# A GRU-and-attention kernel: the division of the attention heads in turned 32 by 32 blocks, and another order in the prologue

**Profile.** The page is one execution under the profiler, slowest core; times in us unless marked ns, Lnnn a source line. Parts: engine busy times, 40 slices in busy tenths (PEclk is TensorE's granted clock), DMA queues, the critical chain, the costliest instruction groups (busy, mean ns, idle before and its releaser), DMA issues.

```text
span 2703.5 us, 159498 instructions
## 1 busy us (share of the span) xinstructions
PE 2537.0 (94%) x69506; PEld 1991.7 (74%) x69506; DVE 1943.2 (72%) x7034; ACT 1078.8 (40%) x3639; POOL 1228.1 (45%) x3026
## 2 busy tenths in 40 slices
PE   5688797878999999999999999999999999999999
PEld 2334343537888788888888888888888888888888
DVE  3767677665666877777787778777777777878622
ACT  5374727263333333333333333333333333333333
POOL 1535333133332555455545545554554555455454
PEclk9799999899999999999999999999999999999999
DMA  4100000001111333233333323333332333333254
GB/s 170 56 3 18 3 17 3 2 2 43 49 51 51 94 97 96 84 105 94 92 99 94 92 86 107 92 100 93 92 99 86 99 96 94 91 87 90 84 152 134
DMA packets 144747, 209.40 MB, mean 77 GB/s; under 512 B 16432, under 2 KB 86320, under 8 KB 143664
## 3 DMA queue, kind: packets, MB, share of 16 engines
q1 hardware_dynamic: 142896, 195.01, 24.0%
q10 hardware_dynamic: 1152, 4.19, 0.4%
HBM read 185.51 MB, written 13.63 MB: 74 GB/s over the span
## 4 chain that ended last, share of the span: by engine, by line
PE 71%; DVE 3%; POOL 1%; issue 1%; ACT 1%; DMA 0%; DVEq 0%; POOLq 0%; ACTq 0%
PE ps L1216 27%; PE ps L1251 25%; PE ps L1266 12%; PE ps L1228 6%; PE ps L1240 2%; POOL hidf L908 1%; DVE turn_n L1097 0%; DVE fresh L1110 0%; DVE turn L1100 0%; DVE hcur L1115 0%; DVE hcur L1112 0%; DVE npre L1103 0%; ACT cand L1004 0%; POOL hid L920 0%; DVE h L1113 0%
## 5 line engine op out<-in xcount | busy, mean ns | idle before, releaser
L1216 PE MATMUL ps<-whh,hcur 128*32 128x128 f16 x49152 | 792.2, 220 | 24.0 <-DVE hcur L1115 12.0
L1216 PEld LDWEIGHTS ps<-whh,hcur 128*32 128x32 f16 x49152 | 694.5, 97 | 147.4 <-DVE hcur L1115 119.3
L1251 PE MATMUL ps<-hb,w 128*128 128x256 f16 x6400 | 781.8, 273 | 0.1
L1251 PEld LDWEIGHTS ps<-hb,w 128*128 128x128 bf16 x6400 | 602.9, 98 | 95.4 <-DMA w<-in_w 0.4
L900 POOL COPY hb<-hcur 128x32 f16<-128x32 f16 x512 | 169.6, 331 | 665.3 <-DVE hcur L1115 665.3
L997 ACT ACTIVATE r<-ur 128x16 f32<-128x16 f32 x512 | 110.6, 216 | 826.6 <-DVE ur L1091 826.6
L1266 PE MATMUL ps<-hid,w 128*128 128x256 f16 x3200 | 428.3, 273 | 2.2 <-POOL hid L920 1.8
L1266 PEld LDWEIGHTS ps<-hid,w 128*128 128x128 bf16 x3200 | 312.3, 98 | 39.8 <-issue 3.0
L908 POOL TENSOR_TENSOR hidf<-up 128x256 f32<-128x256 f32 x400 | 291.8, 729 | 97.8 <-POOL hid L920 51.0
L920 POOL TENSOR_TENSOR hid<-hidf,hid 128x256 f16<-128x256 f32 x400 | 269.0, 672 | 62.2 <-ACT hid L993 62.2
L1088 DVE STREAM_TRANSPOSE turn<-ps 128x128 f32<-128x128 f32 x512 | 161.8, 316 | 179.5 <-PE ps L1216 170.4
(11 more groups left out here) (155 smaller groups left out, 3222.5 us busy)
## 6 DMA issues: line engine op xcount, KB each, us to landing
w<-in_w SPq DMA_DIRECT2D x400, 256.0 KB, 2.7
w<-in_w SPq DMA_DIRECT2D x400, 128.0 KB, 2.7
gi_scratch<-gis SPq DMA_DIRECT2D x72, 128.0 KB, 1.7
spare<-gi_scratch SPq DMA_DIRECT2D x36, 128.0 KB, 2.8
gi<-gi_scratch SPq DMA_DIRECT2D x36, 128.0 KB, 2.7
x2T<-in_xT SPq DMA_DIRECT2D x4, 1024.0 KB, 7.1
out<-xo ACTq DMA_DIRECT2D x8, 512.0 KB, 4.3
stage<-in_W_hh SPq DMA_DIRECT2D x1, 3072.0 KB, 10.8
```

Source lines behind the costliest of these rows:

```text
L1216: mm = pe.matmul(ps[j * COLS:(j + 1) * COLS, bank, 0:P], hcur[:, k], whh[:, s, k, at:at + P], start=(k + s == 0), stop=(k == KT - 1 and s ...
L1251: mm = pe.matmul(ps[:, UB[u], w * TOK:(w + 1) * TOK], w13[:, u, w, k], hb[:, f % 2, s, k].rearrange("p b t -> p (b t)"), start=(w + k + s ...
```

**Timings so far.**

| | us |
|---|---|
| time, median of 3 | 2704.85 |
| profiled execution, its own time | 2705.32 |
| its span in the profile | 2703.5 |
| PE busy | 2537.0 (94%) |
| DVE busy | 1943.2 (72%) |
| ACT busy | 1078.8 (40%) |
| POOL busy | 1228.1 (45%) |

**Reference program.**

```python
# x: (4, 512, 512), cond: (4, 512); all weights float32 or bfloat16
u = grid_sample_1d(x, cond)                    # interpolation, done as a product with a "hat" matrix
q, k, v = (bitlinear(u, w) for w in (wq, wk, wv))   # sign(w) times mean(|w|); 32 heads of 16, 8 of k and v
scores = einsum('bskgd,btkd->bkgst', q, k) / sqrt(16)
probs = softmax(where(causal, scores, -inf))
out = einsum('bkgst,btkd->bskgd', probs, v)
x = x + bitlinear(out, wo)
h = scan(gru_cell, cond, x)                    # 512 steps, W_hh 512 x 1536
x = x + moe_ffn(h)                             # 16 experts of 352 and a shared one of 704, top 2
```

**Modification.** Three things. The division: VectorE turns each 32 by 32 block of the tile, so that a head's denominator is one element in 32 of a row; it takes the reciprocal of 16 elements of each partition instead of 512, multiplies 256, makes the high and the low float16 halves itself and turns them back into `pairO`. GpSimd has no part in it any more, and TensorE's banks come free after the first turn (`pv_read`). The prologue: ScalarE loads its function table with a small activation first, VectorE makes the high half of x of batch 0, the hat of batch 1 is made between the interpolation's copies, and its halves stand between the values' copies and the queries. The weight sums, the one matmul over them and the scales stand ahead of the score phase of batch 0 instead of within it, and the quota of batch 0 is 4, 5, 6, 7 from the first tile on.

```diff
@@ -81,7 +81,7 @@
         pairO = sb("pairO", [P, QT, S], F16)
         kq = sb("kq", [P, 2, 2, 2, S], F16)
         qd = sb("qd", [P, 2, S], F16)
-        od = qd
+        share = sb("share", [P, ST * 4], F32)
         qq = sb("qq", [P, 2, QT, S], F16)
         va = sb("va", [P, 2, ST, NKV, 2 * HD], F32)
         mx = sb("mx", [P, ST, QT * 4], F32)
@@ -92,14 +92,16 @@
         pairX = spare[:, 4 * S:8 * S].bitcast(F16).rearrange("p (w k s) -> p w k s", w=2, k=KT)
         gi0 = spare[:, 0:M3 * B * TB].rearrange("p (m b t) -> p m b t", m=M3, b=B)
         x2s = pairU[:].rearrange("p w k s -> p (w k s)")[:, 0:2 * KT * B * TB].rearrange("p (w k b t) -> p w k b t", w=2, k=KT, b=B)
-        den, num, on = dist[:, 0], dist[:, 1], dist[:, 2:4]
+        turned_out = dist[:, 0].rearrange("p (i r) -> p i r", r=32)
+        scaled = dist[:, 1, 0:S // 2].rearrange("p (i r) -> p i r", r=HD)
+        halves = dist[:, 2, 0:S // 2].bitcast(F16).rearrange("p (i w r) -> p i w r", w=2, r=HD)
         parts = stage[:, 4 * S:].rearrange("p (n s) -> p n s", n=8)
         prob = stage[:, 4 * S:].rearrange("p (g j s) -> p g j s", g=2, j=4)
         st_wq, st_wk, st_wv = stage[:, 0:8 * S], stage[:, 8 * S:10 * S], stage[:, 10 * S:11 * S]
         st_wo = x2T[:, :, 2:4, :].rearrange("p k b s -> p k (b s)")
         st_wih = stage[:, 0:KT * D].rearrange("p (k m) -> p k m", k=KT)
 
-        const_in, grid_in, h_in = sem("const_in"), sem("grid_in"), sem("h_in")
+        cst_in, const_in, grid_in, h_in = sem("cst_in"), sem("const_in"), sem("grid_in"), sem("h_in")
         x_in = [sem("x_in%d" % b) for b in range(B)]
         wk_in, wv_in, wq_in, wo_in, wih_in, whh_in = (
             sem("wk_in"), sem("wv_in"), sem("wq_in"), sem("wo_in"), sem("wih_in"), sem("whh_in"))
@@ -116,13 +118,13 @@
         u_cp, k_cp, q_cp, o_cp = sem("u_cp"), sem("k_cp"), sem("q_cp"), sem("o_cp")
         s_full, max_done, exp_done, pv_done = sem("s_full"), sem("max_done"), sem("exp_done"), sem("pv_done")
         nm_done, nm_turned, nmT_done = sem("nm_done"), sem("nm_turned"), sem("nmT_done")
-        dve_step, on_done, od_done, on_split = sem("dve_step"), sem("on_done"), sem("od_done"), sem("on_split")
+        dve_step, pv_read, on_split, primed = sem("dve_step"), sem("pv_read"), sem("on_split"), sem("primed")
         o_done, x2_done, x2s_hi, x2s_lo = sem("o_done"), sem("x2_done"), sem("x2s_hi"), sem("x2s_lo")
         g_done, gi_done = sem("g_done"), sem("gi_done")
 
         NG = QT * ST
         NP = 2 * NG
-        QUOTA = ([0, 0, 0, 1, 0, 0, 0, 9] + [4, 6, 8, 10] * 6, [4, 6, 7, 9] * 8, [4, 6, 7, 9] * 8,
+        QUOTA = ([4, 5, 6, 7] * 8, [4, 6, 7, 9] * 8, [4, 6, 7, 9] * 8,
                  [0] * 6 + [8] * 4 + [0] * 3 + [10] * 19)
         block = ctx.enter_context(nc.Block())
 
@@ -147,7 +149,7 @@
                 sp.dma_start(x2T[:, :, b, :], a["xT"][b].rearrange("(k p) s -> p k s", p=P)).then_inc(x_in[b], 16)
 
             load_grid(0)
-            sp.dma_start(cst[:], a["cst"]).then_inc(const_in, 16)
+            sp.dma_start(cst[:], a["cst"]).then_inc(cst_in, 16)
             load_x(0)
             sp.dma_start(st_wk, a["wk"].rearrange("p k n -> p (k n)")).then_inc(wk_in, 16)
             sp.dma_start(st_wv, a["wv"].rearrange("p k n -> p (k n)")).then_inc(wv_in, 16)
@@ -247,12 +249,6 @@
                     for k in range(KT):
                         nc.gpsimd.tensor_tensor(x2s[:, 1, k, 0:B - 1], x2T[:, k, 0:B - 1, 0:TB], x2s[:, 0, k, 0:B - 1],
                                                 ALU.subtract).then_inc(x2s_lo, 1)
-                need(pool, o_done, b * KT)
-                for t in range(QT):
-                    pool.wait_ge(on_done, b * QT + t + 1)
-                    nc.gpsimd.tensor_scalar(od[:, t % 2], on[:, t % 2], cst[:, 5:6], None, ALU.mult).then_inc(od_done, 1)
-                    pool.wait_ge(od_done, b * QT + t + 1)
-                    nc.gpsimd.tensor_tensor(pairO[:, t], on[:, t % 2], od[:, t % 2], ALU.add).then_inc(on_split, 1)
 
         @block.scalar
         def _(act):
@@ -284,6 +280,7 @@
                 for n in range(KT):
                     act.wait_ge(u_done, b * KT + n + 1)
                     nc.scalar.copy(pairU[:, 0, n], ps[:, 6 + n % 2, :]).then_inc(u_hi, 1)
+                    hat_part(b + 1, n)
 
             def next_hat(b, k):
                 if b < B and k < KT:
@@ -342,15 +339,6 @@
                     act.wait_ge(q_done, b * QT + n + 1)
                     need(act, q_out, b * QT + n - 1)
                     nc.scalar.activation(qd[:, n % 2], ps[:, 6 + n % 2, :], ACT.Identity, scale=cst[:, 4:5]).then_inc(q_dup, 1)
-                    if b + 1 < B:
-                        if n < KT:
-                            hat_part(b + 1, n)
-                        elif n == KT:
-                            hat_end(b + 1)
-                        elif n == KT + 1:
-                            hat_high(b + 1)
-                        elif n == KT + 2:
-                            x_high(b + 1)
 
             def gi_part(first, last):
                 for m in range(M3):
@@ -359,8 +347,9 @@
                     nc.scalar.activation(gi0[:, m, first:last], ps[:, 6 + m % 2, 0:(last - first) * TB].rearrange("p (b t) -> p b t", t=TB),
                                          ACT.Identity, bias=bias[:, 0, m:m + 1]).then_inc(gi_done, 1)
 
-            act.wait_ge(const_in, 16)
-            x_high(0)
+            act.wait_ge(ones_set, 1)
+            nc.scalar.activation(sums[:, 7:8], ones[:, 0:1], ACT.Abs).then_inc(primed, 1)
+            act.wait_ge(cst_in, 16)
             for k in range(KT):
                 hat_part(0, k)
             hat_end(0)
@@ -368,9 +357,12 @@
             sign(sgk[:].rearrange("p k n c -> p (k n c)"), st_wk, wk_in)
             sign(sgv[:].rearrange("p k c -> p (k c)"), st_wv, wv_in)
             u_high(0)
+            hat_end(1)
             sign(sgq[:].rearrange("p k n c -> p (k n c)"), st_wq, wq_in)
             act.wait_ge(ones_set, 2)
             k_and_v(0)
+            hat_high(1)
+            x_high(1)
             q_twice(0)
             sign(sgo[:].rearrange("p (k t) d -> p k (t d)", k=KT), st_wo, wo_in)
             for b in range(B):
@@ -467,6 +459,8 @@
             link(nc.vector.tensor_scalar(grid[:], grid[:], float(D - 1), 0.0, ALU.mult, ALU.max))
             nc.vector.tensor_scalar(grid[:], grid[:], float(D - 1), None, ALU.min).then_inc(grid_done, 1)
             dve.sem_inc(grid_step, 2)
+            dve.wait_ge(x_in[0], 16)
+            nc.vector.tensor_copy(pairX[:, 0], x2T[:, :, 0, :]).then_inc(x_hi, 1)
             dve.wait_ge(x_hi, 1)
             nc.vector.tensor_tensor(pairX[:, 1], x2T[:, :, 0, :], pairX[:, 0], ALU.subtract).then_inc(x_lo, 1)
             dve.wait_ge(hat_hi, 1)
@@ -475,22 +469,21 @@
             weigh(st_wv, sums[:, 2:3], wv_in)
             for n in range(KT):
                 u_low(0, n)
-            weigh(st_wq, sums[:, 0:1], wq_in)
+                if n == 1:
+                    weigh(st_wq, sums[:, 0:1], wq_in)
             for n in range(2):
                 k_low(0, n)
+            weigh(st_wo, sums[:, 3:7], wo_in)
             for n in range(QT):
                 q_split(0, n)
+            scales()
+            dve.wait_ge(const_in, 5 * 16)
+            nc.vector.tensor_tensor(bias[:, 0, 0:2 * KT], bias[:, 0, 0:2 * KT], bias[:, 1, 0:2 * KT], ALU.add).then_inc(bias_ready, 1)
             for b in range(B):
                 for i in range(NP):
                     g, half = divmod(i, 2)
                     tile, st = divmod(g, ST)
                     h0 = 4 * tile + 2 * half
-                    if b == 0 and i == 2:
-                        weigh(st_wo, sums[:, 3:7], wo_in)
-                        dve.wait_ge(const_in, 6 * 16)
-                        nc.vector.tensor_tensor(bias[:, 0, 0:2 * KT], bias[:, 0, 0:2 * KT], bias[:, 1, 0:2 * KT], ALU.add).then_inc(bias_ready, 1)
-                    if b == 0 and i == 10:
-                        scales()
                     dve.wait_ge(s_full, b * 2 * NP + i + 1)
                     nc.vector.tensor_reduce(mx[:, st, h0:h0 + 2], pair(b * 2 * NP + i)[:, :, 0:(st + 1) * P], AX.X,
                                             ALU.max).then_inc(max_done, 1)
@@ -501,17 +494,18 @@
                 nc.vector.tensor_copy(nmT[:], ps[:, 6, 0:S // 2].bitcast(F16)).then_inc(nmT_done, 1)
                 if b + 2 < B:
                     dve.wait_ge(hat_lo, b + 3)
-                need(dve, on_split, b * QT)
+                need(dve, o_done, b * KT)
                 for t in range(QT):
                     dve.wait_ge(pv_done, b * NG + (t + 1) * ST)
-                    need(dve, on_done, b * QT + t)
-                    po = ps[:, 6 + t % 2, :]
-                    nc.vector.stream_shuffle(num, po, [r % HD for r in range(32)]).then_inc(dve_step, 1)
-                    steps[0] += 1
-                    link(nc.vector.stream_shuffle(den, po, [HD + r % HD for r in range(32)]))
```

(31 more changed lines are left out.)

**Estimate beforehand.** The change acts in attention, the scan keeping its length; TensorE bounds batch 0's score phase, the last division the batch ends. Savings 3 + 7 + 8 + 5.5 = 23.5 us take 2704.85 to 2681.5, range 2672 to 2692.

**After the run.** The edit hardly moved the run time (-0.45%).

The changed kernel takes 2692.43 us (median of 6 runs, 2689.06 to 2695.95) against 2704.41 us (2701.68 to 2707.33) for the kernel before: a ratio of 0.9955, 95% interval 0.9943 to 0.9968, so 12.0 us faster. The forecast was 2681.5 with a range of 2672 to 2692: the direction was right and the gain half of what was forecast.

The account below looks back on a forecast made before the run.

Parts of the forecast that it names:

- The division at the batch ends: Where a batch ends, the next maxima wait for the last division; its shortening was to save three times 2.9, say 8 us.
- The end of the last batch: At the last batch TensorE's 8.49 us wait for division and GpSimd's pair was to fall to about 3, saving 5.5 us.
- The prologue: Before the score phases: TensorE starts interpolation 5 us earlier, waits about 2 us longer for the keys; 3 us net.
- the score phase of batch 0: First score phase, bound by TensorE: scales outside GpSimd's subtraction and fill work done before the stall shorten it some 7 us.
- the 10 of the forecast: The prologue's 3 us and the 7 us of batch 0's score phase, taken together.
- the longer wait for the keys: In the prologue, ScalarE's added hat part and Relu ahead of wq's signs make TensorE wait about 2 us longer.
- The value phases: Within a value phase the division's saving, from 5.5 us a tile to about 2.6, is hidden behind ScalarE's exponentials.
- The strongest case against it: ScalarE's queue delays GpSimd's W_hh subtraction by 10 us and more, and float16 turns cost more than shuffles: about 2712; slower, chance 0.02.

**Why the prediction was too high in its gain.**

The main cause of the measured outcome: the change saves about 24 us, and half of it is lost to a collision of VectorE and GpSimd that the change itself brings about. With GpSimd's subtraction for W_ih put behind the last division, and nothing else changed, the kernel took 2680.38 us in place of 2692.43; the kernel before took 2704.4.

- **The division at the batch ends (forecast: 3 x 2.9, say 8 us; measured: 4 us lost).** This is the step that failed. It took the division for a sum of VectorE's own instructions (5.5 us a tile down to about 2.6) and didn't ask what GpSimd would do with the time it is given. The division's length was nearly right where nothing disturbs it: 3.0 us at the last batch. But the subtraction for the low half of W_ih, 4.06 us, stood in GpSimd's queue behind GpSimd's half of the division. Without that half it starts as soon as ScalarE's cast of W_ih is done, at 198.76, just when VectorE's last division is on the way (197.44 to 204.5), and VectorE's cast stood still: it took 4.03 us where it takes 0.29. The three batch ends, from the start of the last division to the next batch's first maxima, grew from 5.4 us each to 7.0, 6.7 and 6.7. With the subtraction put behind the last division they were 2.9 each. That is 4.1, 3.7 and 3.7 us less, together 11.6 of the 12 us by which these two kernels differ. With the new division alone put into the kernel before, the batch ends were 7.0, 6.7 and 6.7 us as well, and that kernel was only 4.8 us faster than before (6.2 by the ratio of the times).
- The Trainium skill states the rule in "SBUF — State Buffer", section "SBUF: two separate sides": VectorE and GpSimd share a port pair that is "an **exclusive lock**, not a bandwidth split", taken for a whole instruction by the one that starts first, and VectorE contends for it in a mode with two ports or, against a GpSimd instruction that reads SBUF, with two inputs in SBUF. The traces agree: the subtraction began at 198.76 and the cast at 198.94, the cast with one input in SBUF and the product with two (4.16 us) both waited out the subtraction, which reads SBUF, and maxima read from PSUM didn't wait. Whether the cast runs in a mode with two ports no trace shows.
- **A sign of it was in the trace before.** The prediction named the product of 128x1 in the scales (the factors by which the products with the sign matrices are scaled) that took 5.74 us and ended with GpSimd's subtraction of W_hh. It used this for the prologue, where the same product then took 0.16 us, and not for the new division, which beside its reciprocal works on SBUF with a product, a cast and a subtraction where the old one had a product alone.
- **The end of the last batch (forecast 5.5 us).** From the last division to the scan's start it went from 28.7 to 22.2 us, so 6.5. Of these, 5.4 are TensorE's wait (8.49 us before, 3.12 now), as forecast. The other 1.1 were not in the forecast: the product behind the wait took 8.77 us in place of 9.92, at a mean granted clock of 0.81 in place of 0.71. There is no subtraction for W_ih after the last batch.
- **The prologue (forecast 3 us) and the score phase of batch 0 (forecast 7 us).** With the new prologue alone, the old division put back, the kernel was 7.1 us faster than before (8.7 by the ratio, interval 6.0 to 11.6), so the time alone doesn't exclude the 10 of the forecast. The profiles do for the first of the two terms: the 3 of the prologue itself did not come. In the profile of the changed kernel TensorE did start at 14.57 in place of 20.20, but the first maxima came no earlier (67.2 against 66.5). The forecast took 2 us for the longer wait for the keys, which was 6.79 us in place of 4.24. The keys behind it took 6.06 us in place of 5.30, at a mean granted clock of 0.59 in place of 0.68 (a mean of the levels of 1.2 and 2.4 GHz). From the start of the queries to the last of their halves it was 19.4 us in place of 17.5, where the forecast had expected no difference: ScalarE made the hat's and x's halves for 3.8 us ahead of the queries, TensorE stood 1.99 us, and behind that wait the granted clock was 0.76 from 51 to 58 us, where before it was 1.00, the upper level, from 48 to 58. And the scales (65.45 to 66.96), moved ahead of the maxima, took another 1.4 us that the forecast had put at nothing. The clock behind the wait was not decisive: with the new prologue alone it was 1.00 from 51 to 58 us and the queries took 17.7 us, but there the keys took 6.34 us, and the first maxima came at 66.6. What was won lies in the score phase: 32 matmuls of fill work (the forecast had counted two pieces of the interpolation as 24, but they are 32) were done before TensorE had to wait for the subtraction of W_hh, and the weight sum and the scales no longer stand between the maxima. In the profiles this phase took 81.5 us before and 72.7 to 76.6 in the four kernels with the new prologue: 5 to 9 less, about the 7 of the forecast.
- **The value phases (forecast: hidden).** They took 227.0 us before and 227.3 after, although VectorE's work per tile fell from 5.5 to 3.0 us. In the three other profiles with the new division or its variants they took 224.3, 224.3 and 226.5, so up to 3 us of gain there is not excluded; in the main the step was right.
- **The range and the sum.** 2672 to 2692 missed the time by 0.4 us. (The terms give 2681.35, put down as 2681.5, and 3 x 2.9 is 8.7, put down as 8.) The sum had no term for a new collision. The strongest case against it was looked for in ScalarE's queue, which was to push GpSimd's subtraction of W_hh back by 10 us and more; that subtraction started at 72.95 in place of 73.61, so a little earlier. With the collision taken out the change gains 24.0 us, close to the forecast's 23.5, and that closeness is in part luck: the three batch ends then give 7.4, the last one 6.5, and prologue and first score phase 7.1, together 21.0 by the medians, and the other 3 are in no term and no larger than what the medians leave open.

**What to carry to other kernels.**

When a change takes work off an engine, ask what stands next in that engine's queue, when it will now start, and what it will meet. On VectorE and GpSimd look at the operands: here a product with two inputs in SBUF and a cast within SBUF, each of which began just after a GpSimd subtraction of 4.06 us had begun, took 4.16 and 4.03 us, while maxima read from PSUM took their usual time beside it. So place long GpSimd work beside VectorE work that reads PSUM; one wait did that here and was worth 12.0 us, as much as the whole change without it. Look in the trace for an instruction that takes many times the median of its line (0.29 us in the median, 4.03 at most): here that was a wait, and the columns of idle time didn't show it.

**What the runs showed of the hardware that was not expected.**

- The hold-up is counted as busy time: at the batch ends VectorE showed no idle time behind the start of the last division, and the cast's line had a mean of 644 ns over 32 where the median was 294.
- GpSimd lost nothing: its subtraction took 4.06 us beside the held cast and 4.06 us beside the maxima.
- Not all of VectorE's work within SBUF was held up: the float16 turn took its usual 0.71 us beside a GpSimd instruction of 1.98 us (203.60 to 205.58), and in the kernel before the reciprocal took its usual 3.35 us beside GpSimd's sum of the halves (205.81 to 206.96).
- The turn of a 128x512 tile took 717 ns from PSUM in float32 and 711 ns within SBUF in float16: half the bytes were no faster (the source differs too, so the two effects are not told apart).
- The reciprocal went from 3353 ns for 512 elements of each partition to 253 ns for 16. If its time grows evenly with the elements, that is (3353 - 253) / 496 = 6.25 ns an element, an estimate from these two; the product of 256 elements took 425 ns.
